# Fixed row regions per expert, second-layer quantization inside the expert groups, one shared step behind the experts

### What is the reference?

```python
# first feed-forward: 1024 tokens, 16 experts, width 1024
probs = softmax(x @ router_weight); top_vals, top_idx = top_k(probs, 4)
h = silu(x @ gate_e) * (x @ up_e)                # for the tokens of expert e
routed = sum over e of aff[:, e] * (h @ down_e)
shared = (silu(x @ shared_gate_w) * (x @ shared_up_w)) @ shared_down_w
x = x + routed + shared
# between: normalisation over channels, per-image channel statistics, their median, a sigmoid gate
# second feed-forward: 8 experts, width 256, and a shared one
def weight_quant(w):
    s = 1.0 / clip(mean(abs(w)), 1e-5)
    return clip(round(w * s), -1, 1) / s
```

### What does the change do?

It does five things. Rows are scattered to a region of 1024 rows for each expert number, so that a row's place needs no ranking, and three blocks of 128 rows of each region are zeroed ahead instead of one dense table; the routing on VectorE moves into the first window, with the ranking behind it and the tables in the second. The two buffers of split weights become a ring of 8 chunk slots, of which a group uses 6. The space that this frees holds two raw second-layer matrices and one quantized one: the nine matrices are loaded, summed, rounded and signed during the late expert groups, stored to DRAM (wq_rows), and read back at the end. The sums of magnitudes move from ScalarE to VectorE. The last of the four shared windows runs behind the experts, with the shared weights loaded and split a second time; the routed sums are loaded and added during it.

```diff
@@ sizes and regions
+    NRING = 8
...
-    NSW = T // SWIN
+    NEARLY, NLATE = 3, 1
+    assert NEARLY + NLATE == T // SWIN
     SIZES = (312, 304, 304, 296, 280, 272, 272, 264, 248, 240, 240, 240, 240, 232, 224, 216)
     assert len(SIZES) == E0 and max(SIZES) <= 320
-    BASES = [sum(SIZES[:r]) for r in range(E0)]
-    OVB = -(-sum(SIZES) // P) * P
     MAXOV = T * K0 // P
-    XROWS = OVB + MAXOV * P
+    XBASE = MAXOV * P
+    XROWS = 2 * XBASE + (E0 + 1) * T
+    FILLED = -(-max(SIZES) // P)
...
-    wide = [SWIN] * NSW + list(SIZES)
+    wide = [SWIN] * NEARLY + list(SIZES) + [SWIN] * NLATE
+    R0, R1 = NEARLY, NEARLY + E0
...
-        wbuf = sb("wbuf", [P, 2, 2, EW], F16)
+        wbuf = sb("wbuf", [P, (NRING + 4) * CH], F32)
+        ring = wbuf[:, 0:NRING * CH].bitcast(F16).rearrange("p (s h n) -> p s h n", s=NRING, h=2)
+        xreg = wbuf[:, NRING * CH:(NRING + 4) * CH]
...
+        def group(w):
+            return 0 if w < R0 else min(w, R1) - R0 + 1
+        def slot_of(w, c):
+            return (NPC * group(w) + c) % NRING
+        def slot_free(w, c):
+            g, was = divmod(NPC * group(w) + c - NRING, NPC)
+            v = R0 - 1 if g == 0 else R0 + g - 1
+            return (s_gu, 2 * (unit0[v] + (was + 1) * per_piece[v])) if was < 4 else (s_down, block0[v + 1])
+        def layer1_of(w):
+            return w - R0 - 6 if 0 <= w - R0 - 6 <= E1 else None
...
@@ sync: zero fill, layer-1 weights, loads of the groups
-            sp.dma_start(xs_dram.rearrange("(t p) n -> p t n", p=P),
-                         zrow.bitcast(I32).unsqueeze(1).to_broadcast([P, XROWS // P, XW // 2])).then_inc(s_zx, 16)
+            for j in range(FILLED):
+                sp.dma_start(xs_dram[XBASE:XBASE + E0 * T, :].rearrange("(e t p) n -> t p e n", e=E0, p=P)[j],
+                             zrow.bitcast(I32).unsqueeze(1).to_broadcast([P, E0, XW // 2])).then_inc(s_zx, 16)
+            def load_layer1(m):
+                if m >= 2:
+                    sp.wait_ge(s_wq, m - 1)
+                else:
+                    sp.wait_ge(s_ord, 2)
+                g, d = (sWg, sWd) if m == 0 else (Wg[m - 1], Wd[m - 1])
+                sp.dma_start(lraw[m % 2][:, 0:CC * C].rearrange("p (k n) -> p k n", k=CC),
+                             g.rearrange("(k p) n -> p k n", p=P)).then_inc(s_lw[m % 2], 16)
+                sp.dma_start(lraw[m % 2][:, CC * C:LW].rearrange("p (k n) -> p k n", n=C),
+                             d.rearrange("(k p) n -> p k n", p=P)).then_inc(s_lw[m % 2], 16)
+            def store_quantized(m):
+                sp.wait_ge(s_wq, m + 1)
+                sp.dma_start(wq_dram[m * P:(m + 1) * P, :], lout).then_inc(s_wst, 16)
...
-            for w in range(NSW, NWIN):
-                r = w - NSW
-                e = sp.value_load(ordi[0:1, r:r + 1], min_val=0, max_val=E0 - 1)
+            for w in range(R0, R1 + 1):
+                if routed(w):
+                    r = w - R0
+                    e = sp.value_load(ordi[0:1, r:r + 1], min_val=0, max_val=E0 - 1)
                 for c in range(NPC):
-                    n = NPC * (r + 1) + c
+                    n = NPC * group(w) + c
+                    if c == 3 and layer1_of(w - 3) is not None:
+                        store_quantized(layer1_of(w - 3))
+                    if c == 3 and layer1_of(w - 1) is not None:
+                        load_layer1(layer1_of(w - 1))
                     if c == 5:
-                        for b, (b0, m) in enumerate(blocks[w] if r == 0 else []):
+                        for b, (b0, m) in enumerate(blocks[w] if w == R0 else []):
                             sp.wait_ge(s_scat, 16 * TT * K0)
+                            sp.wait_ge(s_late, 16 * NLATE * SWIN // P)
                             sp.dma_start(xs[0:m, b, :].bitcast(I32),
-                                         xs_dram[BASES[r] + b0:BASES[r] + b0 + m, :]).then_inc(s_xsl[b], 16)
+                                         xs_dram[bass.ds(e * T + XBASE + b0, m), :]).then_inc(s_xsl[b], 16)
                     if n - NSTG < NPC:
                         sp.wait_ge(s_cv0, n - NSTG + 1)
                     else:
                         sp.wait_ge(s_lo, n - NSTG - NPC + 1)
-                    load_chunk(stage[:, n % NSTG, :], s_stage[n % NSTG], e, c)
+                    if routed(w):
+                        load_chunk(stage[:, n % NSTG, :], s_stage[n % NSTG], e, c)
+                    else:
+                        load_shared(n, c)
...
+            sp.wait_ge(s_vend, 1)
+            sp.wait_ge(s_lo, (GROUPS - 1) * NPC)
+            for j, (i0, i1) in enumerate(SUMS):
+                sp.dma_start(gring[:, i0:i1, :], acc_dram[i0 * P:i1 * P, :].rearrange("(t p) n -> p t n", p=P))\
+                    .then_inc(s_acc[j], 16)
+            sp.wait_ge(s_wst, 16 * (E1 + 1))
+            sp.dma_start(wq_x, wq_dram[0:LX * P, :].rearrange("(m p) n -> p m n", p=P)).then_inc(s_wqr, 16)
+            sp.dma_start(wq_s, wq_dram[LX * P:(E1 + 1) * P, :].rearrange("(m p) n -> p m n", p=P)).then_inc(s_wqr, 16)
...
@@ scalar: conversion into the ring, rounding and sign
-                n = NPC * (w - NSW + 1) + c
-                if w == NSW:
-                    act.wait_ge(s_rt, 1)
+                n = NPC * group(w) + c
+                if n < NRING:
+                    act.wait_ge(s_ord, 2)
                 else:
-                    act.wait_ge(s_down, block0[w - 1])
+                    act.wait_ge(*slot_free(w, c))
                 act.wait_ge(s_stage[n % NSTG], chunk_landed(n))
-                act.activation(wbuf[:, (w - NSW + 1) % 2, 0, c * CH:(c + 1) * CH], stage[:, n % NSTG, :], ACT.Copy,
+                act.activation(ring[:, slot_of(w, c), 0, :], stage[:, n % NSTG, :], ACT.Copy,
                                scale=WSCALE).then_inc(s_hi, 1)
+            def weight_round(m):
+                act.wait_ge(s_sw, m + 1)
+                act.activation(lraw[m % 2][:, 0:CC * C], lraw[m % 2][:, 0:CC * C], ACT.Identity, bias=magic[:, :],
+                               scale=sw[:, m, 0:1]).then_inc(s_mag, 1)
+                act.activation(lraw[m % 2][:, CC * C:LW], lraw[m % 2][:, CC * C:LW], ACT.Identity, bias=magic[:, :],
+                               scale=sw[:, m, 1:2]).then_inc(s_mag, 1)
+            def weight_sign(m):
+                act.wait_ge(s_mag, 2 * (m + 1))
+                if m >= 1:
+                    act.wait_ge(s_wst, 16 * m)
+                act.activation(lout, lraw[m % 2], ACT.Sign, bias=nmagic[:, :]).then_inc(s_wq, 1)
...
+                    if layer1_of(w - 1) is not None and q == 1:
+                        weight_round(layer1_of(w - 1))
+                    if layer1_of(w - 1) is not None and q == 2:
+                        weight_sign(layer1_of(w - 1))
...
@@ vector: the routing, late sums, sums of magnitudes
+                link(dve.scalar_tensor_tensor(out=pos, in0=tix[:, 0:E0].unsqueeze(1).to_broadcast([P, TT, E0]),
+                                              scalar=float(T), in1=pos, op0=ALU.mult, op1=ALU.add))
...
             def routing_0(at):
                 if at == 0:
                     route_softmax()
+                    route_more()
                 elif at == 1:
-                    route_more()
+                    route_same()
                 elif at == 2:
-                    route_same()
-                elif at == 3:
                     route_mask()
+                elif at == 4:
+                    route_counts()
+                    route_places()
+                    route_slots(range(K0))
+                    route_rows()
+                    route_done()
+                    route_order()
             def routing_1(at):
                 if at == 0:
-                    route_counts()
-                    route_places()
-                elif at == 1:
-                    route_order()
-                elif at == 2:
                     route_over()
-                elif at == 3:
-                    route_rows_of()
-                elif at == 4:
-                    route_slots(range(K0))
-                    route_rows()
                     route_tables()
-                    route_done()
+                    dve.sem_inc(s_ord, 1)
...
+            def sums(i0, i1):
+                for j, (a0, a1) in enumerate(SUMS):
+                    if i0 == a0:
+                        dve.wait_ge(s_acc[j], ACC0[j] + 16)
+                dve.tensor_tensor(res[:, i0:i1, :], res[:, i0:i1, :], gring[:, i0:i1, :], ALU.add).then_inc(s_comb, 1)
+            def late_sums(at):
+                if at == 3:
+                    sums(0, 2)
+                    dve.wait_ge(s_comb, 1)
+                    stats(0, res[:, 0, :])
+                    stats(1, res[:, 1, :])
+                elif at == 4:
+                    sums(2, 4)
+                    sums(4, 8)
+                    dve.wait_ge(s_comb, 3)
+                    for i in range(2, NEARLY * SWIN // P):
+                        stats(i, res[:, i, :])
...
```

(172 more changed lines are left out.)

496 lines of the change are left out of this document (219 added, 277 removed).

### What did one profiled run look like?

One profiled execution on the slowest core, in us unless ns is written; L12 is line 12 of the kernel. 1 busy time (PEld: TensorE's weight loads), 2 busy tenths in 40 slices (PEclk: granted clock), 3 DMA queues, 4 the chain that ended last, 5 costly groups with the idle time before them and its releaser, 6 DMA issues.

```text
span 1057.4 us, 16246 instructions
## 1 busy us (share of the span) xinstructions
PE 867.8 (82%) x6120; PEld 608.0 (57%) x6127; DVE 671.9 (64%) x1287; ACT 516.6 (49%) x665; POOL 206.9 (20%) x216
## 2 busy tenths in 40 slices
PE   5887999999999999999999999999991315534652
PEld 4434777876576576677667887777780313511211
DVE  6267458535656656756766566667533976857973
ACT  4522422234544545565556554555613995435651
POOL 5000010470011011011111111010111001456554
PEclk8899999999999999999999999999996555556665
DMA  9994005348666657667676787787455361023127
GB/s 334 341 367 175 1 1 181 143 185 277 214 187 205 216 152 221 221 187 219 199 241 204 223 250 237 229 258 218 124 197 157 129 248 55 1 114 126 41 88 190
DMA packets 136509, 194.41 MB, mean 184 GB/s; under 512 B 10108, under 2 KB 86012, under 8 KB 136173
## 3 DMA queue, kind: packets, MB, share of 16 engines
q1 hardware_dynamic: 119830, 154.76, 44.0%
q0 software_dynamic: 11184, 30.09, 10.6%
q10 hardware_dynamic: 5415, 8.49, 2.4%
HBM read 145.63 MB, written 47.69 MB: 183 GB/s over the span
## 4 chain that ended last, share of the span: by engine, by line
PE 57%; DVE 18%; ACT 9%; issue 8%; DMA 4%; POOL 4%; SPq 0%; ACTq 0%; DVEq 0%; POOLq 0%
PE ps L1903 30%; PE ps L1913 16%; ACT wbuf L838 4%; DVE hbuf L1289 2%; PE ps L1825 2%; PE ps L1924 2%; POOL xg_rows L693 2%; ACT area L818 1%; PE ps L1893 1%; DVE wbuf L1309 1%; DMA area<-og_rows,back 1%; DMA acc_rows<-xbs,slot 1%; PE ps L1797 1%; POOL area L717 1%; DVE bst L1041 1%
## 5 line engine op out<-in xcount | busy, mean ns | idle before, releaser
L1903 PE MATMUL ps<-area,wbuf 128*128 128x256 f16 (+11 forms) x3840 | 437.5, 275 | 1.4 <-ACT area L818 1.1
L1903 PEld LDWEIGHTS ps<-area,wbuf 128*128 128x128 f16 x3840 | 372.6, 98 | 58.8 <-issue 3.4
L1309 DVE SCALAR_TENSOR_TENSOR wbuf<-area,wbuf 128x2048 f16<-128x2048 f32 x96 | 217.2, 2290 | 109.6 <-ACT wbuf L838 109.6
L1913 PE MATMUL ps<-wbuf,area 128*128 128x512 f16 (+5 forms) x960 | 212.5, 379 | 2.8 <-DVE area L1298 2.6
L838 ACT ACTIVATE wbuf<-area 128x2048 f16<-128x2048 f32 x96 | 179.9, 1905 | 1.0 <-issue 1.0
L638 POOL DMA_INDIRECT acc_rows<-xbs,slot x40 | 63.0, 1574 | 496.6 <-DVE xbs L1344 340.7
L1913 PEld LDWEIGHTS ps<-wbuf,area 128*128 128x128 f16 (+5 forms) x960 | 98.0, 104 | 107.9 <-DVE area L1298 6.5
L1289 DVE SCALAR_TENSOR_TENSOR hbuf<-ps,sil 128x512 f32<-128x512 f32 (+11 forms) x112 | 60.4, 540 | 62.7 <-PE ps L1903 62.4
L799 ACT ACTIVATE sil<-ps 128x512 f32<-128x512 f32 (+11 forms) x112 | 53.0, 473 | 82.6 <-PE ps L1903 82.5
L806 ACT CAST area<-hbuf 128x512 f16<-128x512 f32 (+5 forms) x48 | 28.6, 595 | 123.0 <-DVE hbuf L1289 123.0
L809 ACT CAST area<-hbuf 128x304 f16<-128x304 f32 (+5 forms) x64 | 27.6, 431 | 99.0 <-DVE hbuf L1289 99.0
(11 more groups left out here) (356 smaller groups left out, 969.6 us busy)
## 6 DMA issues: line engine op xcount, KB each, us to landing
area<-_L_ffn_gate_up_proj_dram SPq DMA_DIRECT2D x128, 512.0 KB, 4.6
area<-in_L_ffn_down_proj_dram SPq DMA_DIRECT2D x32, 1024.0 KB, 7.0
xs_rows<-area SPq DMA_DIRECT2D x1, 17192.5 KB, 50.8
area<-in_L_ffn_Wg_dram SPq DMA_DIRECT2D x8, 1024.0 KB, 5.8
xbs<-xs_rows ACTq DMA_DIRECT2D x22, 264.5 KB, 4.7
area<-in_L_ffn_Wd_dram SPq DMA_DIRECT2D x8, 512.0 KB, 6.7
acc_rows<-rtb POOLq DMA_DIRECT2D x1, 2304.0 KB, 14.8
wbuf<-in_x_dram SPq DMA_DIRECT2D x4, 512.0 KB, 6.0
```

The lines of the kernel that those rows point to most:

```text
L1309: dve.scalar_tensor_tensor(out=wbuf[:, at, 1, c * CH:(c + 1) * CH], in0=stage[:, n % NSTG, :], scalar=WSCALE, in1=wbuf[:, at, 0, c * CH:(c ...
L1903: last = pe.matmul(to[:, j * n:(j + 1) * n], wbuf[:, par, wh, n0:n0 + P], xT(at, n)[:, xh * CC + k, :], start=first, stop=(k == CC - 1 and ...
L1913: last = pe.matmul(to[0:m, :], hT(n)[:, kk, hh, b0:b0 + m], wbuf[:, par, wh, n0:n0 + C], start=(kk == 0 and hh == 0 and wh == 0), stop=(kk ...
```

### How long did it take before?

| what | before |
|---|---|
| median of 3 runs | 1066.62 us |
| profiled execution: time, span | 1059.57 us, 1057.4 us |
| TensorE busy | 867.8 us (82%) |
| VectorE busy | 671.9 us (64%) |
| ScalarE busy | 516.6 us (49%) |
| GpSimd busy | 206.9 us (20%) |
| first-block gate and up matmuls (L1903) | 437.5 us |
| first-block down matmuls (L1913) | 212.5 us |
| moved by DMA | 194.41 MB, 184 GB/s |

### What did the forecast say?

TensorE was taken to bound the kernel from about 116 to 791.5 us. From 1066.6 us, 37 us saved at the end and 7 us added gave about 1036 us, between 1018 and 1058.

### What happened to the run time?

New time over old: 1.0151, so slower.

The changed kernel took 1078.89 us (median of 4 runs, 1075.39 to 1083.66) against 1063.34 us for the kernel before (4 runs beside it); the ratio is 1.0151, with a 95% interval of 1.0081 to 1.0221. It is slower, by 16 us.

The account below looks back on a forecast made before the run.

Parts of the forecast that it names:

- the 30 us forecast: Whole kernel: 37 us taken off and 7 us added, from 1066.6 to about 1036 us.
- the savings at the end: Behind 791.5 us: 29 us behind the experts, 5 us of rounding and 3 us of scale operations, together 37 us.
- TensorE bounds the groups, and 6 us more on ScalarE fit on average: Late expert groups: TensorE busy 30.48 of 31.30 us, so ScalarE's added 6.1 us (23 of 31.3) fit on average.
- 0.5 us a group: Nine late expert groups: allowance because both engines work in order and TensorE is only two banks ahead.
- the 23 us forecast: Nine late groups: ScalarE busy 23 of 31.3 us with 6.1 us of second-layer work added.
- 7.5 us of additions and not 7: Added time: 0.5 us in each of nine groups and 3 us in the first window, given as 7 us.
- The way to a slower kernel that was named: Nine groups: rounding delays ScalarE's conversions, each loses 5 us, 45 against 37, about 1075 us; slower had chance 0.04.
- 29 us behind the experts: From 791.5 us to the normalisation: a shared step's matmuls cover all but about 6 us, so 29 us go.
- 8 us from the scales and the rounding off the end: End: 5 us for the last matrix's quantization before the softmax, 3 us for scale operations between the median's rounds.
- 3 us for the routing in the first window: First window: 3 us allowed as added time because the routing now waits in line there.

### Why was the prediction wrong?

The main cause of the slowdown is where the rounding and the sign of the second-layer weights stand in ScalarE's order inside the nine late expert groups. Those groups took 317.01 us in place of 281.39, 35.62 us more; with the two operations moved behind the sixth conversion of the group, and nothing else changed, they took 288.45 us and the kernel 1052.36 us, 0.65% less than the kernel before (ratio 0.9935, 0.9914 to 0.9956), where the change as it was made was 1.5% slower. Even so that is a gain of 8 us and not of the 30 us forecast, mostly because the savings at the end were counted too high as well (37 us, against 23.8 us measured).

- **TensorE bounds the groups, and 6 us more on ScalarE fit on average: right about the load, wrong about the cost.** The prediction allowed 0.5 us a group, as both engines work in order and TensorE is only two banks ahead; this is the step that failed, and it measured 4.0 us a group (35.62 / 9), of which the place of the two operations makes 3.2 us (28.56 / 9). ScalarE was busy 22.73 of 33.82 us in a group of 240 rows, near the 23 us forecast, so on average it was not full. (Two sums of the forecast are slightly off: its terms give VectorE 23.3 us and not 24, where 24.50 were measured, and 7.5 us of additions and not 7.) But around the two operations it was busy 13.34 of 14.90 us: 3.3 us of rounding and 2.9 us of sign stood ahead of the silu of the last two quarters, which in the last then started 8.92 us after the quarter's first matmul; with the move it was 4.74 us. TensorE spends the down stretch waiting for exactly that result (2.62 us in a group), while ScalarE has its free time later, during the down matmuls, where the same work cost the groups of 240 rows nothing (31.34 us, as in the kernel before). The lead of two banks did not cover this, because TensorE gets through only 18 of the 48 down matmuls before it needs the last quarter's result. The Trainium skill, page "Perfetto Trace Analysis", section "Optimizing Scalar/DVE Operations", says that where Scalar or Vector aren't saturated but cause bubbles on other engines, breaking up instructions may let work complete sooner; the trace agrees that a ScalarE that was not saturated over the group caused the bubbles, and moving the instructions removed those of the 240-row groups without breaking any up.
- **A second price was not in the sum at all: the clock.** In five of the nine groups the granted clock in the matmuls behind TensorE's longest wait (2.62 to 3.62 us) was 0.69 to 0.82; in the other four (2.30 to 2.62 us) it was 1.00. TensorE's busy time in the nine groups was 290.65 us against 281.67 us with the move, 9.0 us, all but 0.1 us of it in those five.
- **The way to a slower kernel that was named is close to the one that came.** It was that the rounding delays ScalarE's conversions, at 5 us a group and 1075 us in all. The groups lost 4.0 us each, but to the late silu and not to late conversions: of TensorE's 26.36 us of idle time 22.4 us were waits for the low part of h and 3.3 us for the silu. That 1075 us lies so near the 1078.89 us measured is in part luck, as it takes off 37 us at the end, where 23.8 us were measured. A slower kernel was given a chance of only 0.04: the forecast weighed busy times over a whole group and not when each result of ScalarE is needed.
- **29 us behind the experts: right in mechanism, mis-sized, 21.85 us measured.** The prediction counted the 34.70 us from 791.5 us on, where the first of the last expert's two result blocks was ready. The last down matmul ended only at 796.63 us, 5.17 us later; from there it was 29.53 us. What stays behind the late step is 7.68 us, where 6 us were allowed: VectorE still takes statistics of the earlier row tiles for 2.0 us after the last matmul.
- **8 us from the scales and the rounding off the end: 1.9 us measured** (231.24 to 229.33 us from the normalisation to the end). The 3 us for the scale operations between the median's rounds came: from the normalisation to the gate matmuls it was 58.82 us in place of 61.55. The 5 us for the last matrix's rounding ahead of the softmax did not, and this step was wrong in mechanism. In the kernel before, the sign (L938) ended at 915.18 us, but VectorE's last operation ahead of the softmax's exponential (L1608) ended at 915.12 us anyway, so taking ScalarE's work away could save less than 0.1 us there. The sign had also held back GpSimd's products, until 915.32 us. Without it these run beside VectorE's eight normalisations, which take 8.49 us in place of 3.74, and the stretch from the gate matmuls to the exponential's table load took 31.56 us in place of 27.67. With GpSimd held back by a wait the normalisations took 3.74 us again and this stretch 28.31 us, still no less than before the change; the next stretch, up to the first scatter, took 18.44 us in place of 15.45, and the kernel 1080.01 us.
- **3 us for the routing in the first window: 5.2 us measured** (42.13 against 36.90 us). TensorE waits 3.06 us for the mask, and the window's granted clock is 0.93 against 0.96. Not forecast at all: the first expert's transposes now stand behind the down matmuls. The last early window grew by 3.23 us and the first expert by 1.69 us; with the transposes put back between the matmuls, the window took 32.69 us again and the expert 41.58 in place of 42.20 us, so they make 3.8 us of these 4.9 us. The other 1.1 us came in that run with a wait of 1.40 us for VectorE's part of h, against 0.32 us in the kernel before; why it is longer is not shown. The total did not resolve the gain (1080.48 us).

ScalarE's sign (L938), VectorE's last operation ahead of the exponential (L1608) and the ScalarE operation that comes next, in the kernel before, on the timeline:

```profile
912.33 2.85 ACT L938 ACTIVATE wbuf<-area,nmagic 128x3072 bf16<-128x3072 f32 x1
914.90 0.22 DVE L1608 TENSOR_TENSOR wbuf<-wbuf,rt 128x64 f32<-128x64 f32 x1
915.16 0.21 ACT L958 ACTIVATE sig<-sig 128x8 f32<-128x8 f32 x1
```

TensorE's wait for the mask in the first window, VectorE's line above and TensorE's below it, on the timeline after:

```profile
143.17 0.23 DVE L1272 TENSOR_SCALAR rtb<-rtb 128x128 f32<-128x128 f32 x1
...
143.45 0.49 PE L1992 MATMUL ps<-rtb,upper 128*128 128x128 f32 x2 [3.06 <-DVE rtb L1272]
```

### What carries over to other kernels?

Filling an engine's idle share with other work is free only in the part of the loop in which nobody waits for that engine: look up on the timeline when its result is needed next, and put the long operations behind that point. Here 6 us of work cost about 2.5 us in each group of 240 rows where the clock held, more where it fell, in one place and nothing in the other. And count what a tail saves from the last matmul, not from the first result that comes out of it. An operation on the chain that ended last is worth only the time to the next-latest one: 5 us were counted for the rounding ahead of the softmax, and less than 0.1 us lay between its end and VectorE's.

### What did the runs show of the hardware?

- The granted clock fell behind TensorE's waits in five of the nine late groups: 0.78 after 3.25 us, 0.82 after 2.62 us, 0.69 after 2.88 us, 0.79 after 3.16 us and 0.81 after 3.62 us. Waits of 2.30, 2.59 and twice 2.62 us in the other four were followed by 1.00, so the same wait of 2.62 us was followed by either. The same order of ScalarE's work therefore cost 2.5 us in one group (31.34 to 33.82 us) and 5.4 us in another (30.93 to 36.32 us).
- VectorE's tensor_scalar on 128x512 took 0.54 us alone and mostly 1.48 us while GpSimd multiplied tiles in SBUF; its tensor_tensor took 0.69 us alone and 1.63 to 1.65 us beside the same products. Moving GpSimd only moved the loss. The Trainium skill, page "SBUF — State Buffer", section "Who interferes with whom", states that both of these VectorE operations can contend with GpSimd for a shared pair of ports; the trace agrees, with the numbers just given.
